# Sums, LayerNorm parts and signs regrouped around two attentions, and the lower halves of an FFN's hidden tiles moved from GpSimd to VectorE

## The diff under test

- First attention. ScalarE takes the sums of chunks 8 and 9, VectorE keeps 10 and 11 (one each in batches 1 and 2). VectorE's LayerNorm is split: the statistics follow the evacuation of the output sums, the inverse root follows the next batch's k. Three of the signs (5, 6, 7) follow the last exponentials. TensorE waits, before it writes the sums' bank again, for VectorE's reads of it (v_sum) and no longer for the finished threshold and scales.
- Second attention. The same split of LayerNorm; ScalarE's normalizes of number 7 and 8 stand ahead of the copies of the transposed probabilities, those of 9 and 10 behind the last batch.
- First FFN. The lower half (lo0) is subtracted by VectorE, between the tile's first quantizer step and its others; GpSimd only waits for the product (h).
- Both FFNs. GpSimd forms the whole numbers of the next tile ahead of the stripe products (norm, dequant), not behind them.

```diff
--- before.py
+++ after.py
@@ -282,6 +282,7 @@
         v_bq = sem("v_bq")
         v_dsum = sem("v_dsum")
         v_thr = sem("v_thr")
+        v_sum = sem("v_sum")
         v_mdiag = sem("v_mdiag")
         v_sc0 = sem("v_sc0")
         v_end = sem("v_end")
@@ -474,11 +475,6 @@
                     for i in range(4 * b, 4 * b + 4):
                         round_chunk(i)
 
-            def lo0(n):
-                pool.wait_ge(ff[0].hi, n + 1)
-                pool.tensor_tensor(lring[:, n % 4, :], sring[:, n % 2, :], hring[:, n % 4, :],
-                                   ALU.subtract).then_inc(ff[0].lo, 1)
-
             def norm(s):
 
                 c0 = scale_cols(s)
@@ -507,16 +503,16 @@
 
             def quantizer(phase, n):
 
+                if n + 1 < len((CUM0, CUM1)[phase]):
+                    for m in steps_at(phase, n + 1):
+                        if m % NQ in (2, 4, 6):
+                            whole(m)
                 for s in range(NSTR + 4):
                     if FIRST_AT[s] == (phase, n + 2):
                         norm(s)
                 for s in range(NSTR + 4):
                     if DONE_AT[s] == (phase, n - 1):
                         dequant(s)
-                if n + 1 < len((CUM0, CUM1)[phase]):
-                    for m in steps_at(phase, n + 1):
-                        if m % NQ in (2, 4, 6):
-                            whole(m)
 
             def add_x(b, tiles):
                 pool.wait_ge(ff[0].y_rd, 4 * (b + 1))
@@ -525,7 +521,8 @@
 
             for n in range(N0):
                 b, j = divmod(n, NT0)
-                lo0(n)
+
+                pool.wait_ge(ff[0].h, n + 1)
                 if n:
                     quantizer(0, n)
                 if b >= 1 and j == 2:
@@ -701,35 +698,37 @@
             o_evac(0, 0)
             exps(0, 1)
             sum_abs(7)
+            q_evac(0, 2)
             ternary(0)
-            q_evac(0, 2)
             ternary(1)
+            sum_abs(8)
             pt_copy(0, 1)
+            normalize(0, 0, range(TT))
+            o_evac(0, 1)
+            exps(0, 2)
+            sum_abs(9)
+            q_evac(0, 3)
             ternary(2)
-            o_evac(0, 1)
-            normalize(0, 0, range(TT))
-            exps(0, 2)
             ternary(3)
             ternary(4)
-            q_evac(0, 3)
-            ternary(5)
             pt_copy(0, 2)
             x_hi(at[0], 0)
-            ternary(6)
             o_evac(0, 2)
             normalize(1, 1, range(TT))
             exps(0, 3)
+            ternary(5)
+            ternary(6)
             ternary(7)
+            pt_copy(0, 3)
             act.wait_ge(v_sc0, 1)
             silu(0, 0)
-            pt_copy(0, 3)
-            hi0(0)
             ternary(8)
             o_evac(0, 3)
+            hi0(0)
             silu(0, 1)
             normalize(2, 2, range(TT))
+            hi0(1)
             ternary(9)
-            hi0(1)
             ternary(10)
             ternary(11)
 
@@ -762,18 +761,12 @@
             act.wait_ge(v_bq, 2)
             act.wait_ge(nf.stt, NQ * STRIPES0)
             q_evac(1, 0)
-            exps(1, 0)
-            q_evac(1, 1)
-            pt_copy(1, 0)
-            normalize(7, B - 1, range(TT))
-            o_evac(1, 0)
-            for b in range(1, B):
+            for b in range(B):
                 exps(1, b)
                 if b + 1 < B:
                     q_evac(1, b + 1)
-                else:
-                    act.wait_ge(v_g1, 1)
-                    silu(1, 0)
+                if b in (1, 2):
+                    normalize(6 + b, (b + 2) % B, range(TT))
                 pt_copy(1, b)
                 if b == 1:
                     for kt in range(KT):
@@ -782,11 +775,14 @@
                 if b == 2:
                     x_hi(at[1], 0)
                 if b == 3:
-                    hi1(0)
+                    act.wait_ge(v_g1, 1)
+                    silu(1, 0)
                 o_evac(1, b)
-                normalize(7 + b, b - 1, range(TT))
+            hi1(0)
+            normalize(9, 1, range(TT))
             silu(1, 1)
             hi1(1)
+            normalize(10, 2, range(TT))
 
             def w_hi_group(c, g):
                 t, r = divmod(c, 2)
@@ -904,10 +900,9 @@
 
             def sums(b):
 
-                if b < 2:
-                    pe.wait_ge(a_sum, 4 * (b + 1))
-                else:
-                    pe.wait_ge(v_dsum, 4)
+                pe.wait_ge(a_sum, (4, 8, 10)[b])
+                if b == 2:
+                    pe.wait_ge(v_dsum, 2)
                 m = pe.matmul(Y[3][:, 0:4], ones[:, :], asum[:, 4 * b:4 * b + 4], start=True, stop=True)
                 if b == 2:
                     pe.wait_ge(v_mdiag, 1)
@@ -921,9 +916,7 @@
                 pe.wait_ge(a.o_sb, b + 1)
                 for t in range(TT):
                     if l == 0 and t == 3 and b < 3:
-                        pe.wait_ge(v_thr, b + 1)
-                    if l == 0 and t == 3 and b == 2:
-                        pe.wait_ge(v_sc0, 1)
+                        pe.wait_ge(v_sum, (1, 2, 4)[b])
                     pe.matmul(Y[t][:, :], oT[:, t * P:(t + 1) * P], wo, start=True, stop=True).then_inc(a.y_mm, 1)
 
             def transpose_x(b, kt, ps, done):
@@ -1132,7 +1125,9 @@
 
                 dve.wait_ge(t_sum, m + 1)
                 t = thr[:, m:m + 1]
-                dve.tensor_reduce(t, Y[3][:, 0:4], AX.X, ALU.add)
+                dve.tensor_reduce(t, Y[3][:, 0:4], AX.X, ALU.add).then_inc(v_sum, 1)
+                if m == 2:
+                    dve.tensor_reduce(fac[:, 1:2], Y[3][:, P:2 * P], AX.X, ALU.max).then_inc(v_sum, 1)
                 dve.drain()
                 TS(t, t, float(np.float32(0.7)) / (F0 * H), TINY, ALU.mult, ALU.max)
                 dve.drain()
@@ -1155,8 +1150,6 @@
                 TS(g_sc[:, :], g_sc[:, :], 1.0 / XSCALE, None, ALU.mult)
 
             def ffn0_scales_end():
-                dve.tensor_reduce(fac[:, 1:2], Y[3][:, P:2 * P], AX.X, ALU.max)
-                dve.drain()
                 pow2_of(fac[:, 2:3], fac[:, 1:2])
                 inverse_pow2(fac[:, 3:4], fac[:, 2:3], -4)
                 TS(u_sc[:, :], u_sc[:, :], 1.0 / XSCALE, fac[:, 3:4], ALU.mult, ALU.mult)
@@ -1280,6 +1273,10 @@
                 dve.wait_ge(f.silu, n + 1)
                 STT(out=sring[:, n % 2, :], in0=up_ps(n)[:, :], scalar=sc, in1=sring[:, n % 2, :], op0=ALU.mult,
                     op1=ALU.mult).then_inc(f.h, 1)
+
+            def lo0(n):
+                dve.wait_ge(ff[0].hi, n + 1)
+                TTo(lring[:, n % 4, :], sring[:, n % 2, :], hring[:, n % 4, :], ALU.subtract).then_inc(ff[0].lo, 1)
 
             def steps(which):
                 for m in which:
@@ -1382,27 +1379,31 @@
                 maxima(0, b)
                 if b:
                     y_evac(0, b - 1)
+                    layernorm_stats(b - 1, b - 1)
                 if b + 1 < B:
                     k_evac(0, b + 1)
+                    if b:
+                        rsqrt(b - 1, slice(0, TT)).then_inc(ln_st, 1)
                     v_evac(0, b + 1)
+                    pt_copy(0, b)
                 else:
+                    pt_copy(0, b)
                     silu_up(0, 0)
-                pt_copy(0, b)
+                    rsqrt(b - 1, slice(0, TT)).then_inc(ln_st, 1)
                 if b == 2:
                     x_lo(at[0], 0)
+                if b in (1, 2):
+                    down_sum(9 + b)
                 if b < 3:
                     threshold(b)
-                if b:
-                    layernorm(b - 1, b - 1)
                 if b == 0:
                     ffn0_scales()
-                if b == 1:
-                    for i in range(8, NCH):
-                        down_sum(i)
                 if b == 2:
                     ffn0_scales_end()
+            lo0(0)
             silu_up(0, 1)
             y_evac(0, 3)
+            lo0(1)
             layernorm(3, 3)
 
             def t_lo_groups(phase, n, place):
@@ -1424,6 +1425,7 @@
                 which = steps_at(0, n)
                 steps(which[:1])
                 t_lo_groups(0, n, 1)
+                lo0(n)
                 steps(which[1:])
                 if b >= 1 and j == 4:
                     dve.wait_ge(ff[0].xb, 4 * b)
@@ -1457,15 +1459,19 @@
                 maxima(1, b)
                 if b:
                     y_evac(1, b - 1)
+                if b == 1:
+                    dve.wait_ge(ff[0].xb, B * TT)
+                    layernorm_stats(7, B - 1)
                 if b + 1 < B:
                     k_evac(1, b + 1)
+                    if b:
+                        rsqrt(6 + b, slice(0, TT)).then_inc(ln_st, 1)
                     v_evac(1, b + 1)
+                    pt_copy(1, b)
                 else:
+                    pt_copy(1, b)
                     silu_up(1, 0)
-                pt_copy(1, b)
-                if b == 0:
-                    dve.wait_ge(ff[0].xb, B * TT)
-                    layernorm(7, B - 1)
```

(4 more changed lines are left out.)

## The computation

```python
def attn(x, Wqkv, bqkv, Wo, bo):            # layers 1 and 3
    q, k, v = split(einsum('bsc,cf->bsf', x, Wqkv) + bqkv)
    p = softmax(einsum('bqd,bkd->bqk', q, k) / sqrt(d))
    return einsum('bqk,bkd->bqd', p, v) @ Wo + bo

def _bitlinear(x, w, scale):                # layer 2, hidden 2048
    w_abs = jnp.abs(w)
    thr = jnp.mean(w_abs) * 0.7
    wq = jnp.sign(w) * (w_abs > thr)
    return jnp.einsum('bsd,od->bso', x, wq * scale)
# layer 2: _bitlinear(silu(gate) * up, down_w), gate and up by _bitlinear too

# layer 4, hidden 1376: w1, w2, w3 go through nf4_quant_dequant (blocks of 64,
# nearest of 16 codes, times the block's absmax), then
# einsum(silu(x @ dq1.T) * (x @ dq2.T), dq3)

x = _layernorm(x + layer(x))                # after each of the four
```

## Where the time went without the edit

| | |
|---|---|
| median of 3 runs | 1008.84 us (1008.52 to 1010.35) |
| the profiled execution, its own time | 1010.28 us |
| its span in the trace | 1008.5 us |
| PE busy | 908.8 us (90%) |
| DVE busy | 554.6 us (55%) |
| ACT busy | 486.8 us (48%) |
| POOL busy | 376.0 us (37%) |
| first attention, roughly | 0 to 160 us of the span |
| first FFN, roughly | 130 to 553 us |
| second attention, roughly | 545 to 658 us |
| second FFN, roughly | 639 us to the end |

### One profiled run, no edit

The page is one execution under the profiler, slowest core; times in us unless marked ns, Lnnn a source line. Parts: engine busy times, 40 slices in busy tenths (PEclk is TensorE's granted clock), DMA queues, the critical chain, the costliest instruction groups (busy, mean ns, idle before and its releaser), DMA issues.

```text
span 1008.5 us, 11472 instructions
## 1 busy us (share of the span) xinstructions
PE 908.8 (90%) x4260; PEld 445.8 (44%) x4260; DVE 554.6 (55%) x863; ACT 486.8 (48%) x634; POOL 376.0 (37%) x235
## 2 busy tenths in 40 slices
PE   8975586989789998999799879999999999999996
PEld 4543333444334443444355445455454444444442
DVE  1466864576866787677665657665651131131145
ACT  4524373776566865776675144547851023012210
POOL 0560503454755565566654801025541022012100
PEclk9996888999999998999999979999999999999999
DMA  9930052000000020110000000000000000100101
GB/s 354 417 132 0 0 201 107 1 30 29 32 30 30 1 86 26 33 58 29 2 29 29 1 1 1 1 1 1 1 1 1 1 1 0 42 1 1 42 13 72
DMA packets 9991, 46.23 MB, mean 46 GB/s; under 512 B 1488, under 2 KB 2256, under 8 KB 7120
## 3 DMA queue, kind: packets, MB, share of 16 engines
q1 hardware_dynamic: 9360, 44.46, 11.6%
q10 hardware_dynamic: 576, 1.05, 0.3%
HBM read 41.31 MB, written 4.19 MB: 45 GB/s over the span
## 4 chain that ended last, share of the span: by engine, by line
PE 53%; DVE 12%; POOL 11%; issue 11%; ACT 6%; DMA 2%; DVEq 2%; SPq 2%; ACTq 0%; POOLq 0%
PE bank L975 14%; PE bank L966 14%; PE bank L1093 11%; POOL attn L479 4%; PE bank L849 4%; PE bank L1040 3%; POOL attn L506 2%; DVE big L1296 2%; PE bank L861 2%; DMA sc_bc<-dsc_in 2%; POOL big L498 2%; DVE stats L1193 2%; ACT x_nat L604 2%; PE bank L931 1%; PE bank L901 1%
## 5 line engine op out<-in xcount | busy, mean ns | idle before, releaser
L966 PE MATMUL bank<-x_reg,big 128*128 128x512 f16 x1040 | 244.5, 382 | 6.7 <-ACT big L569 3.7
L975 PE MATMUL bank<-x_reg,big 128*128 128x512 f16 x1040 | 246.0, 383 | 0.5 <-ACT sring L662 0.5
L479 POOL TENSOR_TENSOR attn<-sring,attn 128x512 f16<-128x512 f32 x64 | 110.8, 1731 | 182.3 <-ACT attn L670 182.3
L1281 DVE SCALAR_TENSOR_TENSOR sring<-bank,u_sc,sring 128x512 f32<-128x512 f32 x108 | 80.3, 744 | 165.1 <-PE bank L975 149.4
L966 PEld LDWEIGHTS bank<-x_reg,big 128*128 128x128 fp8e4 (+1 forms) x1040 | 102.2, 98 | 132.3 <-issue 13.3
L975 PEld LDWEIGHTS bank<-x_reg,big 128*128 128x128 fp8e4 (+1 forms) x1040 | 102.8, 99 | 120.3 <-issue 5.1
L662 ACT ACTIVATE sring<-bank,g_sc 128x512 f32<-128x512 f32 x108 | 73.4, 680 | 132.0 <-PE bank L966 131.4
L1040 PE MATMUL bank<-big,attn 128*128 128x512 fp8e4 x512 | 126.1, 391 | 4.5 <-DVE attn L1373 2.7
L1296 DVE TENSOR_TENSOR big<-big 128x1408 f32<-128x1408 f32 x36 | 64.6, 1795 | 49.8 <-ACT big L649 49.7
L548 POOL TENSOR_TENSOR attn<-sring,attn 128x512 f16<-128x512 f32 x24 | 30.0, 1252 | 161.4 <-ACT attn L686 161.4
L604 ACT ACTIVATE x_nat<-x_nat,nv 128x512 f32<-128x512 f32 x60 | 44.2, 800 | 86.2 <-DVE nv L1189 86.2
(11 more groups left out here) (144 smaller groups left out, 1102.6 us busy)
## 6 DMA issues: line engine op xcount, KB each, us to landing
big<-w_in SPq DMA_DIRECT2D x24, 704.0 KB, 4.4
big<-gate_T_in SPq DMA_DIRECT2D x4, 1024.0 KB, 12.1
big<-up_T_in SPq DMA_DIRECT2D x4, 1024.0 KB, 21.8
x_nat<-x_nat_in SPq DMA_DIRECT2D x4, 1024.0 KB, 22.3
big<-down_T_in SPq DMA_DIRECT2D x4, 1024.0 KB, 19.7
x_reg<-x_T_in SPq DMA_DIRECT2D x3, 1024.0 KB, 19.7
out<-x_nat SPq DMA_DIRECT2D x3, 1024.0 KB, 5.0
x_reg<-x_T_in ACTq DMA_DIRECT2D x4, 256.0 KB, 5.9
```

What stands on the lines that cost most here:

```text
L479: pool.tensor_tensor(lring[:, n % 4, :], sring[:, n % 2, :], hring[:, n % 4, :], ALU.subtract).then_inc(ff[0].lo, 1)
L966: m = pe.matmul(gate_ps(n)[:, :], w, x, start=(i == 0), stop=(i == len(ops[0]) - 1))
L975: m = pe.matmul(up_ps(n)[:, :], w, x, start=(i == 0), stop=(i == len(ops[1]) - 1))
L1281: STT(out=sring[:, n % 2, :], in0=up_ps(n)[:, :], scalar=sc, in1=sring[:, n % 2, :], op0=ALU.mult, op1=ALU.mult).then_inc(f.h, 1)
```

## On the chip

Run time went down by 3.7%.

The changed kernel takes 971.44 us (median of 4, 970.99 to 975.64) against 1009.19 us for the kernel before beside it: ratio 0.9634, 95% interval 0.9606 to 0.9662. The profiled execution has a span of 969.4 us, 39.1 us less than before.

What follows compares the result with a forecast made beforehand. The prediction took TensorE to wait for other engines' chains in both attentions and the first FFN, with the second FFN bound by TensorE and unchanged. Terms 24 + 11 + 12 = 47 us gave 962 us, range 944 to 984.

Steps and rivals of the forecast that it cites:

- The term for the first FFN: First FFN: 12 of TensorE's 31 idle microseconds come off, by relieving GpSimd of 58 subtractions of 1.77 us.
- the one for the first attention: First attention: 24 us together, from the wait ahead of batch 3's projection, its low clock and part of the scale-row wait.
- 17.78 us of wait ahead of batch 3's projection: First attention: TensorE's late start, behind VectorE's layernorm and four sums ahead of the maxima; all 17.78 us taken off.
- 2.7 us of low clock: First attention: batch 3's projection would run at the full clock, 9.78 to about 7.1 us.
- 10.15 us wait for the scales: First attention: a last output product waits for the scale row; about 3 us counted as coming back.
- several small scale operations to be stalled by GpSimd's rounding: First attention: ahead of batch 3's maxima, where small operations took up to 1.87 us instead of 0.16.
- Second attention, forecast 11 us: Second attention: 12 us off for the late, slow output product, 1 put back for normalizes ahead of copies.
- 9.79 us wait for the attended values: Second attention: output product waits behind ScalarE's copy, itself behind a normalize waiting for VectorE, stalled 6.96 us.
- a chain: First FFN: TensorE waits 11.5 us for VectorE, VectorE 44.4 us for ScalarE, ScalarE 34.7 us for GpSimd's whole numbers.
- the price on VectorE: First FFN: 58 subtractions at an estimated 0.6 us, 35 us more on VectorE, partly repaid by less contention.
- The bound for slower: First FFN: VectorE waits for ScalarE's upper half every tile; 58 tiles losing 1.5 us give back 87 us; slower 0.04.

## Looking back

### Why the prediction was right in its time, and which step failed

The time was forecast at 962 us (944 to 984) and came out at 971.4, faster than 1009.2. The sum of three terms was 47 us, and 37.8 came (39.1 between the two traces). The term for the first FFN was 13 us too large and the one for the first attention 5 too small, so part of the nearness is luck.

**The main cause** is the first attention: its first gate product starts 29.05 us earlier. VectorE works in strict order, and a layernorm of 13.6 us and four sums of 8.9 us stood ahead of batch 2's maxima, while TensorE's next projection waits for the exponentials of those scores. The change puts the LayerNorm parts where VectorE was idle and GpSimd quiet; there the inverse root, ten operations on 4 elements, takes 2.7 us instead of 10. With the layernorm alone put back in one piece, the kernel took 1004.0 us and the first gate product started at 129.40 (129.52 before): without that part the whole gain of the stage is gone. With the sums alone put back it took 979.0 us and the first gate product started 5.1 us later. The losses (32.6 and 7.6 us) can't be added: with the layernorm whole, the first gate product stands at 129.4 without the four sums on VectorE, and at 129.5 with them. Of them 6.4 and 3.0 us lie in the first FFN by the traces, where TensorE runs the same matmuls more slowly.

**First attention, forecast 24 us, measured 29.** The 17.78 us of wait ahead of batch 3's projection and the 2.7 us of low clock came back as forecast (9.78 to 7.03 us in the projection), less a new wait of 0.74 us for VectorE's moved sum. Mis-sized was what comes back behind it, of the 10.15 us wait for the scales: I counted 3 us, and 9.2 came (scores of batch 3 start 19.8 us earlier, the first gate product 29.05). I had expected several small scale operations to be stalled by GpSimd's rounding. It began at 88.96; two operations on 128x1 elements ran right behind that in 0.15 us each, and only one, on 128x16, took 1.51 us instead of 0.23. The three signs behind the last exponentials hold the first gate product for 5.85 us, where one sign held it for 3.74. The scale row is ready at 91.37, before the last output product of its group, so by this trace even the old wait on it would have been met; no run tried that alone.

**Second attention, forecast 11 us, measured 11.65** between the starts, and 11.2 us by the kernel with only this stage's old order put back (982.6 us). The 9.79 us wait for the attended values and the slow output product went (5.62 us at a mean granted clock of 0.65, to 3.60 us at 1.00); two waits of 1.7 us came for the normalizes. I had put back 1 us for these and 3.35 came; that the term still fits is luck, since two waits that I had not counted, 2.27 and 0.87 us for ScalarE's exponentials, went too.

**First FFN, forecast 12 us, measured -1.** This is the step that failed. I reasoned from a chain: TensorE waits for VectorE, that for ScalarE, that for GpSimd's whole numbers, so relieving GpSimd would pay. The two waits behind went as forecast (from tile 7 on 34.7 to 1.1 us and 43.7 to 7.8 us), and TensorE's stayed, 11.5 us before and 13.9 after; of its 31.3 us of idle time there I had counted 12 off, and they became 35.2. What I mis-sized is the price on VectorE: 0.6 us for a lower half, 35 us in all and partly repaid; it was 1.28 us each and 82.2 us for all 64, while the 70 quantizer steps gained 0.05 to 0.15 us each against the kernel before, and 0.17 to 0.22 us, 13 us together, against the changed kernel with the lower halves back on GpSimd. VectorE's busy time from tile 7 on rose from 254.5 to 316.5 of about 359 us, and ScalarE's wait for it from 46.2 to 79.7 us. Two runs split the stage. With both FFN parts taken back the kernel took 972.3 us; with the whole numbers in the new order and the lower halves on GpSimd it took 963.4 (ratio 0.9553, 0.9528 to 0.9577); with both as in the change 971.4. So the order of the whole numbers is worth 9 us with the lower halves on GpSimd, and moving these under the new order costs 8; the fourth combination wasn't run. I had put the two into one term with one sign. In TensorE's idle time over the stage the order is worth 5.5 us (38.7 to 33.2) and the move costs 11.3 (33.2 to 44.5). The rest is the same matmuls running faster or slower: they were busy 379.0, 375.3 and 371.7 us at a mean granted clock of 0.95, 0.96 and 0.97.

Of the 64 lower halves 27 took 0.68 or 0.69 us and the others 1.05 to 2.86. What a long one waits for shows in one place of the timeline after the change:

```profile
...
246.97 1.62 DVE L1293 TENSOR_TENSOR big<-big 128x1408 f32<-128x1408 f32 x1
...
247.13 3.86 POOL L485 TENSOR_TENSOR big<-big,rc 128x1408 f32<-128x1408 f32 x1 [2.42 <-DVE sring L1274]
...
248.67 2.86 DVE L1279 TENSOR_TENSOR attn<-sring,attn 128x512 f16<-128x512 f32 x1
...
260.05 0.69 DVE L1279 TENSOR_TENSOR attn<-sring,attn 128x512 f16<-128x512 f32 x1
...
```

GpSimd's product takes 3.86 us where it takes 2.54 alone: it starts beside VectorE's addition, and from the end of that (248.59) to its own (250.99) there are 2.40 us. VectorE's subtraction then takes 2.86 us where it takes 0.69 alone, and 0.54 us of that lie behind GpSimd's end. The part of each behind the other's end is within 0.15 us of its whole quiet time, so the two run one after the other. The Trainium skill, page "SBUF — State Buffer", section "SBUF: two separate sides", states that a VectorE operation in a two-port mode, or one with two SBUF inputs against a GpSimd operation that reads SBUF, and GpSimd's operation share a port pair as an exclusive lock: whichever starts first holds it for its whole instruction, and the other fully blocks. The trace agrees here, with the 2.40 and 0.54 us. So an operation moved from GpSimd to VectorE can still meet GpSimd's work, now on the engine for which TensorE and ScalarE wait. Making GpSimd run at another phase (no wait for the product) lowered the lower half to 0.93 us and raised one group of quantizer steps from 1.70 to 1.88 us, and the kernel took 977.9 us. So shorter lower halves alone don't win the time back. In that kernel's first FFN TensorE is idle only 1.2 us more, and the same matmuls are busy 6.1 us longer (377.8 against 371.7 us, mean granted clock 0.95 against 0.97); what lowers the clock isn't shown.

**The bound for slower**, that VectorE's wait for ScalarE's upper half would cost 1.5 us a tile, didn't come: of VectorE's 4.2 us of idle time ahead of the 64 lower halves, 0.7 us is put down to ScalarE. The quantizer step between the product and the lower half leaves ScalarE time for the upper half.

### What to carry to other kernels

When an in-order engine stands between scores and the next projection, put the small serial work into its idle time ahead of them, and away from the other engine's long runs: the same ten operations on 4 elements took 2.7 us in one place and 10 in another. When a change has two parts on one chain, price them apart, the receiving engine first: a wait that vanishes from the middle of a chain gives nothing if the engine at its end gets the work. Size a moved operation by its duration beside the work it will meet, here twice the quiet one. And read TensorE's idle time and its busy time apart: kernels with the same first FFN differed by up to 6.4 us there with the same idle time.

### What the runs showed of the hardware that was not expected

- A VectorE subtraction of 128x512 (two SBUF inputs) took 0.69 us quiet and 2.86 us beside a GpSimd product; the mean over 64 was 1.28 us. GpSimd's whole numbers in turn took 1.67 us in the kernel with the lower halves back on GpSimd, and 2.39 us with them on VectorE.
- Operations of 4 elements on VectorE took 0.16 us quiet, and in the kernel with the layernorm in one piece 1.87 us beside GpSimd's rounding (7.83 us for four) and 1.13 to 1.17 us beside its additions (4.92 us for four): about one GpSimd operation each (1.96 and 1.23 us).
- After TensorE's idle stretches the same work ran slower: batch 3's projection took 9.78 us behind 17.78 us of idle (mean granted clock 0.72 of full speed over it), 8.80 behind 4.27 (0.81) and 7.03 behind none (1.00). Such waits are worth more than their own length.
